# Attention between two routed feed-forward parts: two norms of each sequence applied by ScalarE in place of VectorE

**Profile.** How to read it: one execution, slowest core, us unless ns; L and a number is a source line. 1 busy time by engine, 2 the same in 40 slices (tenths; PEclk the granted TensorE clock), 3 DMA queues, 4 the chain that set the end, 5 groups by cost and what they waited for, 6 DMA issues and landing times. The chain is left out here.

```text
span 2011.4 us, 36431 instructions
## 1 busy us (share of the span) xinstructions
PE 1704.0 (85%) x12528; PEld 1385.0 (69%) x12528; DVE 1581.6 (79%) x4382; ACT 1073.7 (53%) x1937; POOL 967.7 (48%) x1010
## 2 busy tenths in 40 slices
PE   4356899983999999999999999999999957799990
PEld 2245677863778777777777777777777745677770
DVE  7667797764888888988888888898888636688784
ACT  2134577763555556555565555655556424577670
POOL 4866501115544464555546546445553324566661
PEclk9999899996999999999999999999999967899995
DMA  7554467740000010010001001001000004576657
GB/s 244 181 208 159 164 247 260 267 156 16 12 9 9 8 21 17 9 20 19 12 16 20 16 12 21 17 9 20 18 12 11 12 11 179 173 244 228 224 196 265
DMA packets 90512, 188.15 MB, mean 94 GB/s; under 512 B 14893, under 2 KB 52442, under 8 KB 79322
## 3 DMA queue, kind: packets, MB, share of 16 engines
q1 hardware_dynamic: 43434, 126.93, 18.6%
q0 software_dynamic: 33840, 46.17, 8.6%
q10 hardware_dynamic: 13056, 12.72, 1.8%
HBM read 131.08 MB, written 54.69 MB: 92 GB/s over the span
## 5 line engine op out<-in xcount | busy, mean ns | idle before, releaser
L1643 POOL TENSOR_TENSOR at_sc<-at_sc 128x512 f32<-128x512 f32 x128 | 198.1, 1548 | 344.7 <-DVE at_sc L1743 344.5
L569 ACT ACTIVATE f_hid<-f_up_ps,f_w 128x512 f32<-128x512 f32 x312 | 213.7, 688 | 184.5 <-PE f_up_ps L433 130.1
L1735 DVE SCALAR_TENSOR_TENSOR at_qk<-at_exps,at_relus 128x512 f32<-128x512 f32 x256 | 182.8, 715 | 100.1 <-ACT at_relus L1552 97.4
L1743 DVE TENSOR_TENSOR at_sc<-at_s_ps,mask 128x384 f32<-128x384 f32 x512 | 251.6, 549 | 1.1 <-PE at_s_ps L1376 1.1
L973 DVE TENSOR_TENSOR f_hid_lo<-f_hid,f_hid_hi 128x512 fp32r<-128x512 f32 x312 | 209.4, 688 | 16.0 <-ACT f_hid_hi L576 6.7
L689 POOL DMA_INDIRECT expert_rows<-f_rows_out,f_dest x156 | 167.7, 1075 | 98.1 <-DVE f_rows_out L1001 61.1
L2050 POOL DMA_INDIRECT x<-finished_rows,slot x120 | 195.7, 1631 | 29.7 <-issue 29.7
L1616 ACT ACTIVATE raw<-at_num_ps 128x512 f32<-128x512 f32 x128 | 76.1, 595 | 241.4 <-PE at_num_ps L1413 220.5
L672 POOL DMA_INDIRECT sent_rows<-f_xn,slot x144 | 147.5, 1024 | 74.3 <-issue 40.6
L1373 PE MATMUL at_s_ps<-at_qk 64*128 64x256 f32 x1024 | 171.0, 411 | 7.2 <-issue 5.6
L1551 ACT ACTIVATE at_exps<-at_proj_ps 128x512 f32<-128x512 f32 x253 | 152.4, 602 | 35.9 <-PE at_proj_ps L1351 29.1
(11 more groups left out here) (349 smaller groups left out, 4836.0 us busy)
## 6 DMA issues: line engine op xcount, KB each, us to landing
f_w<-split_weights SPq DMA_DIRECT2D x78, 1028.0 KB
f_got<-sent_rows SPq DMA_DIRECT2D x78, 264.0 KB
finished_rows<-f_rows_out POOLq DMA_DIRECT2D x39, 256.0 KB, 2.9
split_weights<-f_split SPq DMA_DIRECT2D x8, 1024.0 KB
sent_rows<-f_pads ACTq DMA_DIRECT2D x16, 264.0 KB
x<-in_L_attn_x SPq DMA_DIRECT2D x16, 256.0 KB, 3.9
raw<-in_L_ffn_we SPq DMA_DIRECT2D x16, 256.0 KB
out_x<-x ACTq DMA_DIRECT2D x16, 256.0 KB, 4.5
```

The source lines that it names most:

```text
L569: A(hid[:, c, :], up_bank(n)[:, :], ACT.Silu, bias=w[:, i % RING_W, 4 * HID + c:4 * HID + c + 1].bitcast(FP32)).then_inc(s_silu, 1)
L1643: g.tensor_tensor(sc[:, n % RING_SC, :, 3, :], sc[:, n % RING_SC, :, 1, :], sc[:, n % RING_SC, :, 2, :], ALU.add).then_inc(s_sum, 1)
L1735: stt(full, exps[:, p % 2, :], 1.0, relus[:, p % 2, :], ALU.min, ALU.add).then_inc(s_phi, 1)
L1743: last = tt(flat(sc[:, (n // 2) % RING_SC, 2 * (n % 2) + half, 0:3, :]), s_ps[2 * (n % 2) + half][:, 0:3 * P], flat(mask[:, :, :]), ALU.mult)
```

**Timings so far.**

| | us |
|---|---|
| median of 3 runs (1940.90 to 1946.44) | 1941.07 |
| span of the profiled execution, first to last instruction | 2011.4 |
| attention block, from the end of f1's block to line L1137's last wait | 462.6 to 1655.6 |
| mean granted clock of TensorE | 0.953 of full speed |

**Task.**

```python
x = x + 0.5 * ffn(layernorm(x))     # 8 experts, top 2, router, hidden 512
x = x + attn(layernorm(x))
x = x + 0.5 * ffn(layernorm(x))

def attn(x):                        # linear attention, 16 heads of 64
    x = x + linear_attention(_layernorm(x, ln1_g, ln1_b), Wq, Wk, Wv, Wo)
    h = _layernorm(x, ln2_g, ln2_b)
    return x + gelu(h @ Wf1) @ Wf2
```

**Change tried.** For sequences from the third on (the first two are prepared ahead of the loop), norms A and B are applied by ScalarE as `Identity(scale * x + bias)` with scale = rs and bias = -mean * rs, both per row. GpSimd makes the bias with two more instructions of 128x2 elements (mean * rs, then times -1), still inside `inverse_std`, so ahead of the DMAs that follow in the same unit. ScalarE applies A at the start of unit 1 and B at the start of unit 2, each time ahead of the copy of the numerators. On VectorE both `normalise` calls go, it waits for ScalarE's y instead, and `aggregate("B")` moves from late in unit 1 to right behind `stats("B")`, ahead of `weigh(s, 2)`. For steps from 32 on, `send` moves from unit 1 to unit 2, that is behind `inverse_std("C", s)`.

```diff
+        shift = {n: sb(f"shift_{n}", [P, BQ]) for n in "AB"}
+        mean_rs = {n: sb(f"mean_rs_{n}", [P, BQ]) for n in "AB"}
...
+            def normalise(ln, n, dst, src, done):                    # ScalarE
+                act.wait_ge(s_rs[ln], 2 * n - 2)
+                for q in range(BQ):
+                    last = A(dst(q), src(q), ACT.Identity, bias=shift[ln][:, q:q + 1], scale=rs[ln][:, q:q + 1])
+                last.then_inc(done, 1)
...
+                    if u == 1 and has_z(s):
+                        normalise("A", s + 3, lambda q: y[:, (s + 2) % NRING, q, :], lambda q: k.x[:, xc(s + 2, q)], s_y)
+                    if u == 2 and has_z(s):
+                        normalise("B", s + 3, lambda q: z[:, q, :], lambda q: y[:, (s + 2) % NRING, q, :], s_z)
                     if s < NB:
                         act.wait_ge(s_num, g + 1)
...
             def inverse_std(ln, n):                                  # GpSimd
+                shifted = ln in shift and n >= 3
+                nth = 2 * n - 3 if shifted else n
                 pool.wait_ge(s_mv[ln], n)
                 g.tensor_tensor(ve[ln][:, :], mv[ln][:, :, 1], k.eps[:, 0:BQ], ALU.add).then_inc(s_ve[ln], 1)
-                pool.wait_ge(s_ve[ln], n)
+                pool.wait_ge(s_ve[ln], nth)
                 g.tensor_tensor(rs[ln][:, :], ve[ln][:, :], k.minus_half[:, 0:BQ], ALU.pow).then_inc(s_rs[ln], 1)
+                if shifted:
+                    pool.wait_ge(s_rs[ln], nth)
+                    g.tensor_tensor(mean_rs[ln][:, :], mv[ln][:, :, 0], rs[ln][:, :], ALU.mult).then_inc(s_ve[ln], 1)
+                    pool.wait_ge(s_ve[ln], nth + 1)
+                    g.tensor_scalar(shift[ln][:, :], mean_rs[ln][:, :], -1.0, None, ALU.mult).then_inc(s_rs[ln], 1)
...
-                    if u == 1 and placed_in(s) is not None and s >= NB:
+                    if u == 2 and placed_in(s) is not None and s >= NB:
                         send(placed_in(s), 0)
                         send(placed_in(s), 1)
...
                     if u == 1 and ahead:                             # VectorE
-                        normalise("A", s + 3, lambda q: y[:, (s + 2) % NRING, q, :], lambda q: k.x[:, xc(s + 2, q)], s_y)
                         dve.wait_ge(s_y, s + 3)
                         stats("B", lambda q: y[:, (s + 2) % NRING, q, :])
+                        dve.wait_ge(s_st["B"], s + 3)
+                        aggregate("B")
...
-                    if u == 2 and ahead:
-                        normalise("B", s + 3, lambda q: z[:, q, :], lambda q: y[:, (s + 2) % NRING, q, :], s_z)
...
-                    if u == 1 and ahead:
-                        dve.wait_ge(s_st["B"], s + 3)
-                        aggregate("B")
```

**Outcome.** Change in run time: -0.69%.

The changed kernel takes 1930.08 us (median of 4 runs, 1928.85 to 1931.95) against 1941.29 (4 runs, 1940.90 to 1946.44) of the kernel before on the same chip: ratio 0.9931, 95% interval 0.9912 to 0.9949. It is 11 us faster. Predicted were 1915.5 us in a range of 1904 to 1938, so 25.6 us of gain; the range held it, the size was off by more than half.

A forecast was written before the change was run, and what follows sets the result against it. TensorE's own stream was taken to set the pace, so other engines matter only through its waits. Removing the broadcast's stall (-27.6) and a later end (+2) gave -25.6 us, from 1941.07 to 1915.5 us, range 1904 to 1938.

The forecast's parts named there:

- What bounds the kernel: Steady attention: TensorE, 94.5% busy, sets the pace; VectorE's relief counts only where it shortens TensorE's waits.
- Norm C's wait stays: TensorE's 19.4 us of waits at the transposes for norm C stay as long as before: value 0.
- The value of the stall, -27.6: TensorE's wait at the broadcast for `weigh` behind norm A disappears: -27.6 us over all steps, lower end 23.0.
- half of it comes back: Rival: masks or `an` late by half a us per step, leaving -14 + 2, time 1929; chance 0.12.
- The forecast's own range, 1909 to 1920: Total time from 23.0 to 27.6 for the stall and -4.1 to +2.2 for the end; chance 0.66.
- Cost: nothing: ScalarE's norm A instruction fits its 4.14 us idle gap, and y is ready before VectorE asks for it.
- The end, +2: Attention block's end: sends moved behind norm C delay GpSimd's drain, costing 2 us; lower end -4.1.
- The forecast of 34.7 to 35.2 us for a step: A step in the middle of the attention takes this in place of 35.7 to 36.2 us.
- VectorE was worth more: Rival: the wait for norm C shortens too, giving 24.4 us more, time 1891; chance 0.09.
- all of it comes back at L1299: Rival: TensorE reaches norm C's wait at the transposes earlier and nothing behind moves, about 1941; chance 0.06.
- The wait for y takes the stall's place: Slower rival: VectorE waits for late y ahead of `stats("B")`, time 1957.5 in its example; chance 0.05.
- The engine is the wrong one: Slower rival: norm duration lies on the path, ScalarE's 0.562 replacing 0.344 adds 26 us, time 1969; chance 0.02.

The follow-up runs named there:

- e1: The kernel before, unchanged, profiled a second time: 1944.23 us, ratio 0.9999.
- e7: The kernel before, all norms on VectorE, with `weigh(s, 2)` put ahead of norm A in unit 1: 1927.18 us, ratio 0.9903.
- e5: The kernel before with norm B alone on ScalarE, its aggregation placed as in the change: 1943.86 us, ratio 0.9997.
- e2: The changed kernel with the last sends back in unit 1: 1926.05 us, ratio 0.9909.
- e4: The kernel before with norm A alone on ScalarE; norm B, its aggregation and the sends as before: 1924.61 us, ratio 0.9893.
- e12: The changed kernel with ScalarE's norms only from step 2 on, VectorE doing them in steps 0 and 1: 1928.97 us, ratio 0.9914.
- e3: The kernel before with only the last send moved to unit 2: 1947.49 us, ratio 1.0018.
- e9: The kernel before with its last sends divided, one half in unit 1, the other in unit 2: 1941.08 us, ratio 0.9987.
- e10: The kernel before with norm A on ScalarE from step 2 on, router's projection one unit later, last sends divided between units 1 and 2: 1921.47 us, ratio 0.9871.

**Why the prediction was half right.**

- **What bounds the kernel** was right: PE at its pace, and of VectorE's 120 us of relief in the stretch (97 in 880 us against e1) only PE's wait at the broadcast counts. e7 shows it best: no instruction less on VectorE, 46 us of relief in the same 880 us from the avoided collision, 0.9903. That norm B is worth nothing was right (e5: 0.1 us in a step, ratio 0.9997). Norm C's wait stays, as said: 15.7 us in 29 steps after, 15.9 in 28 in e1 (530 to 1530).
- **The value of the stall, -27.6, failed.** The size of the stall was right: 0.97 to 1.01 us go at the broadcast (1.01 was worked out). The step that failed is that TensorE keeps it. The prediction looked at what VectorE would be late with next and found nothing, but did not look at ScalarE's relu, on which not `phi` alone waits: the next transposes write the bank that it reads. Some 0.3 us of each step came back there at once, a third, in every run without the stall that kept the order on TensorE (e2, e4, e7). The steps gave -19.1 for -27.6. The rival "half of it comes back" named the right time, 1929, by a wrong way: masks and `an` are not late. The forecast's own range, 1909 to 1920, missed; the stated one held the result because it took this rival in, and that it fits so well is luck.
- **"Cost: nothing" for ScalarE's wait failed in step 0.** The 4.14 us gap is that of a full step. Step 0 has no such gap (1.86 us in e1), GpSimd's bias is late there, and the numerators and values queue behind it: +3.1 (e12 takes it away), of which TensorE's two waits for the values show 2.2. A cover read in the middle of a loop was carried to its first steps.
- **The end, +2**, was right in sign and cause (the drain behind the sends); it measured +1.5 in e3's blocks (+3.5 in its median) and +3.9 between e2 and the changed kernel, with a clock in the tail that differs as in e9 and e10, so the size of this term is known to some 2 us only. The drain's part was worked out well: it ended 8.2 us after the last send, where 8.1 was taken from the earlier trace rows.
- **The sum**: -27.6 + 2 = -25.6 was predicted; -19.1 + 3.1 + 3.3 = -12.7 is the attention block's own account, and the medians say -11.
- **The profile it was taken from** was 70 us longer than a usual run. This did no harm to the price of the stall (23.0 us there, 24.6 in e1). The forecast of 34.7 to 35.2 us for a step did suffer: against e1's 34.6 and 35.6 the gain of a step is 0.6 to 0.7, not 1.0.
- **The rivals.** "VectorE was worth more" is out (PE's waits for `an` unchanged), "all of it comes back at L1299" is out for the same reason. "The wait for y takes the stall's place" is out in the middle (y is there 1.2 us early), and in step 0 it is mainly ScalarE's queue that pays for the late bias (VectorE waits 0.28 us for y there). "The engine is the wrong one" is out: in the middle of the block no norm's duration is on the path.

**What to carry to other kernels.**

When a stall of a pacing engine is removed, price its next two or three waits too, also those that the profile does not show: what was hidden behind the stall by less than its length comes back. Before moving work off an engine, try the order of the calls in front of the wait; here one `weigh` ahead of one norm gave most of the gain. Where an instruction takes several times what its like takes, look at what runs beside it on other engines: here norms A and B took 1311 and 1095 ns on average, and C, of the same shape, 344. And read a cover where it is thinnest, in the first and the last steps of a loop, not in its middle.

**What the hardware showed unexpectedly.**

- One VectorE norm instruction on 128x128 took 2374 ns instead of 334 beside GpSimd's 128x512 sum (e1), and two `phi` together 3.28 us at 478.47 in step 0 of the changed kernel, where one takes 0.69 by itself. Behind the sum the same norm cost 342 ns (e7).
- GpSimd's drain takes 6.6 us (6596 or 6604 ns in all 14 profiles here). In the changed kernel it begins 1.6 us after the last send and ends the block; in e1 it begins earlier and the block ends with VectorE.
- The same kernel gave profiled spans of 2011.4 and 1945.8 us at a granted clock of 1.00 in the steady stretch of both. What made the first slow is open.
